# First message layer of a graph network: the layer norm's roots one turn sooner, its scaling at the end of that turn

**Profiler page.** One profiled execution on the slowest core, in us unless ns is written; L12 is line 12 of the kernel. 1 busy time (PEld: TensorE's weight loads), 2 busy tenths in 40 slices (PEclk: granted clock), 3 DMA queues, 4 the chain that ended last, 5 costly groups with the idle time before them and its releaser, 6 DMA issues. The chain is left out here.

```text
span 2316.6 us, 27610 instructions
## 1 busy us (share of the span) xinstructions
PE 1524.3 (66%) x7560; PEld 1072.9 (46%) x7560; DVE 1207.9 (52%) x2798; ACT 909.1 (39%) x2322; POOL 1141.7 (49%) x1100
## 2 busy tenths in 40 slices
PE   3876010128888845777787779999979999533331
PEld 1442000114344414666666657777758777422221
DVE  5776611149999944444444423434445555554541
ACT  4995000006888852222222214444424444222221
POOL 1000135325887867777100017777127777167675
PEclk9998555557889886766766769999979999655555
DMA  6990211117888844322100016777746666599983
GB/s 177 329 425 23 35 17 18 18 42 230 268 267 266 266 138 129 41 41 39 22 14 14 15 41 176 185 187 189 183 115 220 211 206 206 205 317 320 324 317 123
DMA packets 191786, 368.37 MB, mean 159 GB/s; under 512 B 101855, under 2 KB 116070, under 8 KB 188072
## 3 DMA queue, kind: packets, MB, share of 16 engines
q1 hardware_dynamic: 134708, 333.40, 44.1%
q0 software_dynamic: 36768, 23.08, 6.9%
q10 hardware_dynamic: 20179, 10.35, 1.6%
HBM read 191.61 MB, written 212.40 MB: 174 GB/s over the span
## 5 line engine op out<-in xcount | busy, mean ns | idle before, releaser
L1758 POOL DMA_INDIRECT slot_s<-slot_rows,slot_from_i x392 | 395.8, 1010 | 467.2 <-POOLq L1745 348.4
L1907 PE MATMUL p_sums<-p_hot,slot_s 128*66 128x256 f32 x784 | 293.0, 462 | 123.2 <-DVE p_hot L1801 120.1
L1259 POOL DMA_INDIRECT slot_g<-node_floats,slot_node_i x198 | 251.6, 1271 | 124.3 <-issue 63.1
L2132 POOL DMA_INDIRECT out<-slot_g,slot_node_i x198 | 198.2, 1001 | 131.7 <-SPq L2049 67.0
L1856 ACT ACTIVATE p_turn<-p_sums 66x512 f32<-66x512 f32 x196 | 116.1, 593 | 366.3 <-PE p_sums L1908 365.5
L1908 PE MATMUL p_sums<-ident,slot_g 128*66 128x128 f32 x1176 | 258.4, 306 | 0.0
L1754 POOL DMA_INDIRECT slot_s<-node_floats,slot_src_i x196 | 191.4, 977 | 68.9 <-issue 59.4
L1908 PEld LDWEIGHTS p_sums<-ident,slot_g 128*66 128x66 f32 x1176 | 182.0, 160 | 88.5 <-issue 46.5
L1918 PEld LDWEIGHTS p_prod<-slot_slot_w,p_turn 66*128 66x128 f32 x1188 | 194.0, 224 | 48.2 <-issue 45.9
L2086 PE MATMUL fr_ps<-ident,slot_s 128*128 128x128 f32 x392 | 96.2, 428 | 180.5 <-ACT slot_s L2074 180.5
L1813 DVE TENSOR_TENSOR slot_g<-p_r,slot_share 128x128 f32<-128x128 f32 x297 | 86.7, 292 | 230.4 <-ACT p_r L1864 230.2
(11 more groups left out here) (436 smaller groups left out, 3127.0 us busy)
## 6 DMA issues: line engine op xcount, KB each, us to landing
p_z<-z_units SPq DMA_DIRECT2D x98, 512.0 KB, 5.4
z_units<-p_z SPq DMA_DIRECT2D x98, 512.0 KB, 3.3
node_floats<-zero SPq DMA_DIRECT2D x21, 1232.0 KB, 32.2
node_floats<-slot_s SPq DMA_DIRECT2D x49, 528.0 KB, 5.0
slot_s<-node_floats SPq DMA_DIRECT2D x49, 528.0 KB, 6.7
slot_s<-x_rows SPq DMA_DIRECT2D x49, 512.0 KB, 4.1
z_units<-ds_z SPq DMA_DIRECT2D x49, 512.0 KB
slot_s<-z_units SPq DMA_DIRECT2D x49, 512.0 KB, 5.3
```

Of the source, the lines that this page charges most:

```text
L1259: pool.indirect_dma_start(out=slots.g[:, n, :], out_offset=None, in_=net.rows[:, :], in_offset=bass.IndirectOffsetOnAxis(ap=slots.node_i[: ...
L1758: pool.indirect_dma_start(out=slots.s[:, t, 0:GW], out_offset=None, in_=table[:, :], in_offset=bass.IndirectOffsetOnAxis(ap=slots.from_i[: ...
L1907: nc.tensor.matmul(view[:, j, :, :], slots.s[:, 2 * p + j, :], hot[p % HOTS][:, j, :, :], start=True, stop=False)
L2132: pool.indirect_dma_start(out=out[:, :], out_offset=bass.IndirectOffsetOnAxis(ap=slots.node_i[:, n:n + 1], axis=0), in_=slots.g[:, n, 0:F] ...
```

**Starting point.**

| | us |
|---|---|
| median of 3 runs | 2318.06 (2304.87 to 2322.78) |
| the profiled execution's own time | 2318.74 |
| its span | 2316.6 |
| TensorE busy | 1524.3 (66%) |
| VectorE busy | 1207.9 (52%) |
| ScalarE busy | 909.1 (39%) |
| GpSimd busy | 1141.7 (49%) |
| the layer norm's roots, first and last start | 873.4 and 1349.8 |

**Computes.**

```python
h = jnp.maximum(_layernorm(x, axis=-1), 0.0)      # 100000 nodes x 64
x = x + hypergraph_conv_network(h, edge_index)    # two convolutions, 25000 edges
h = jnp.maximum(_layernorm(x, axis=-1), 0.0)      # the layer norm of this case
x = x + gcn_network(edge_index, h)                # three layers:
#   _gcn_conv: h = x @ W; norm = dinv[src] * dinv[dst]
#              agg = segment_sum(h[src] * norm, dst) + dinv^2 * h + b
#   relu, then batch norm over all nodes

def _layernorm(x, axis=-1, eps=1e-05):
    m = jnp.mean(x, axis=axis, keepdims=True)
    v = jnp.var(x, axis=axis, keepdims=True)
    return (x - m) / jnp.sqrt(v + eps)
```

**Modification.** The root of a job stands in ScalarE's program one turn after its squares, where it stood two turns after. VectorE's `vector` is called twice a turn: at the start for the sum of squares of the job before and the centring of the new one, and at the end, behind the one-hots, the parts and the rows, for the scaling of the job whose root was taken in the same turn. The scaling stood at the start of the turn after that one, behind the centring.

```diff
-    def vector(self, dve, step, p):
+    def vector(self, dve, step, p, late):
...
-        for n in self.starting(p):
-            centre(n)
-        for n in self.starting(p - 2):
-            apply(n)
-        for n in self.starting(p - 1):
-            variance(n)
+        if late:
+            for n in self.starting(p - 1):
+                apply(n)
+        else:
+            for n in self.starting(p - 1):
+                variance(n)
+            for n in self.starting(p):
+                centre(n)
 
     def scalar(self, act, p):
         nc, m, net = self.nc, self.m, self.net
-        for n in self.starting(p - 2):
+        for n in self.starting(p - 1):
...
                     if norm:
-                        norm.vector(dve, step, p + lag)
+                        norm.vector(dve, step, p + lag, False)
                     if 0 <= p < PAIRS:
                         hots(p)
                     if 2 <= p < PAIRS + 2:
                         parts(p - 2)
                     if 3 <= p:
                         rows(p - 3)
+                    if norm:
+                        norm.vector(dve, step, p + lag, True)
```

**Effect.** The kernel now needs 6.8% less time.

The changed kernel takes 2161.47 us, the median of 4 runs (2145.04 to 2166.82); the kernel before takes 2318.78 us beside it. The ratio is 0.932, with a 95% interval of 0.9256 to 0.9383: 157 us less, where 98 us less were forecast.

The account below looks back on a forecast made before the run. The wait for the root was taken to bound the first message layer; two pairs go from 9.06 to 7.2 us, saving 90 us over about 48 double turns, plus perhaps 10 us of clock: 2220 us, range 2175 to 2275.

Parts of the forecast that it names:

- The mechanism: First message layer: root waits behind the previous turn's relus, draining the pipeline; VectorE idles 6.52 us, TensorE 2.15 us.
- The slow outcome: Gaps remain in every double turn, clock falls to its low level: about 2340 us; slower by over 1%, chance 0.03.
- The cost in the new loop: The next job's centring, between scaling and next one-hots, adds 1.4 us with the gap to the loop.
- the term for one pair on TensorE: First message layer: TensorE's own part 3.4 us a pair, about 3.1 us of sums and products without its gram.
- the clock's share: Granted clock, 0.69 in the layer, should rise a little as gaps shorten: perhaps 10 us more saved.
- the 7.2 forecast: New loop for two pairs: one pair's work, two relus, root to next sums and centring, 7.2 us.
- 2.06 + 1.4: In the new loop, 2.06 us from the root's start to the next sums, plus 1.4 us of centring.
- two of 0.28: Two ScalarE relus of 0.28 us each, counted in the new loop.
- The floor of 6.7 us for two pairs on TensorE: TensorE's own work for two pairs, 9.06 - 2.35 = 6.7 us; the new loop stands just above it.
- The 90 us forecast for it: Shorter loop in the first message layer saves 1.9 us in each of about 48 double turns: 90 us.
- one pass of 9.06 us: Time for two pairs in the kernel before, from 1209.10 to 1218.16, the base for the 1.9 us saving.

**Why the direction was right and the size too small.**

**The main cause.** The change gained 157 us (ratio 0.932). About 57 us are the shorter wait chain itself, priced at the full clock, and about 100 us are TensorE's clock, which stayed low with the gaps that the kernel before left in TensorE's work and rose when they were filled. Extra products that keep TensorE busy in the gap show the split. The kernel before with its gap filled, and every instruction of its own left in its place, went from 2309.39 to 2191.46 us at a granted clock of 1.00 where it was 0.69: 118 us from the clock alone. The changed kernel with its gap filled took 2134.62 us at the same clock. The two differ by 57 us; the rest of the gain, 157 - 57, is clock. That it is less than 118 us fits the changed kernel's clock without the filling, 0.86 to 0.93.

**The mechanism was named rightly.** The forecast said that ScalarE's root stood behind the relus of a second pair, which drained the pipeline once per double turn (two turns, one of which begins a layer-norm job), and that one turn sooner leaves TensorE a pair to sum meanwhile. VectorE's wait for the root fell from 250.1 us over the layer to 83.3, and TensorE's wait for the one-hots from 120 to 63. With the root's move alone the kernel took 2090.32 us, with the scaling's move alone 2331.03: the root's place is the part that gains. The slow outcome that the forecast allowed for, gaps that stay and a clock that falls to its low level throughout, did not come: the clock rose.

**The cost in the new loop was named rightly too.** The centring, 1.4 us, stands between the scaling and the next one-hots: in one double turn of the changed kernel it runs from 1106.97 to 1108.37 us and the one-hots start at 1108.29 as it ends. That place is pure cost. The kernel that moves only the root keeps the centring ahead of the scaling, where it runs while ScalarE gets to the root, and is another 62 us faster than the whole change, by the ratios (0.932 - 0.9053, of 2318.78 us; the medians, 2161.47 and 2090.32, come from different chips). Some of the 62 us is clock, which is 1.00 there. The changed kernel with its gap filled has 1.00 too, and is 44 us slower (2134.62 against 2090.32).

**The step that failed is the term for one pair on TensorE, and with it the clock's share.** The forecast took 3.4 us a pair, 3.1 without the gram (the last product of a pair), from a double turn that ran partly at the low clock, and left it nearly unchanged: the clock was to rise a little, for "perhaps 10 us more", where about 100 us came from it. In a double turn of the changed kernel at the high clock, the sums and products of one pair take 2.4 us (1102.45 to 1104.8), and the loop 6.31 us instead of the 7.2 forecast. The other terms held: from the root's start to the next sums 3.6 us (1105.17 to 1108.76), where 2.06 + 1.4 were forecast; the relu before the root costs 0.33 us where two of 0.28 were put down. The floor of 6.7 us for two pairs on TensorE was too high for the same reason: with the root's move alone TensorE is 96% busy at the full clock and a double turn takes 4.8 to 5.5 us. So the time of the busy engine was treated as given, when it was in part an effect of the gaps that the wait for the root left.

**The loop's gain alone was misread the other way, and that was luck.** The 90 us forecast for it were 1.9 us in each of about 48 double turns, and the 1.9 us per double turn came from one pass of 9.06 us. At one clock the two loops are 7.2 to 7.4 us and 6.2 to 6.3 us, 1.0 to 1.1 us apart, which over about 48 gives 50 us beside the 57 measured. So 90 + 10 us stood for what was 57 + 100, and the loop's share, put too high, hid part of the clock's. And 9.06 us was one of the shorter double turns: the mean was 9.5 us, with some of 11 us. From there to the mean of 6.6 us after the change it is 2.9 us, and 50 intervals of that give 147 of the layer's 154 us.

**Clock, as the traces show it.** TensorE ran 128x256 sums at 1.06 us for two where the granted clock was at 1.2 GHz and at 0.59 us where it was at 2.4 GHz. Gaps of 1.9 to 2.4 us in front of the sums, one per double turn, went with a clock of 0.67 to 0.72, and gaps of 1.2 to 1.3 us, in double turns of 6.6 us, with 0.86 to 0.93. The kernel before with its gap filled kept 1.0 to 1.3 us of idle time in its 7.2 to 7.4 us and ran at 1.00. The Trainium skill, in "TensorE: Matmul & The Clock Gate", section "What's actually happening", says that the throttled level is the default and that activity releases it; the trace agrees, since added products alone, whose results nobody reads, raised the clock from 0.69 to 1.00.

**What to carry to other kernels.**

Where an in-order engine's instruction is needed early by others, look at what stands ahead of it in that engine's own program: here one turn's difference in the place of a 0.3 us root was worth 219 us by itself (2309.39 to 2090.32). Measure the halves of a change apart: the other half cost 62 us here. When a gap in front of TensorE recurs and the granted clock there is low, price the change at the durations of the high clock, and take a stretch at that clock from the trace instead of the mean; if the clock comes back only in part, as here, the gain stays under that. A few added products in the gap tell what the clock costs before anything is rearranged.

**What the hardware showed that was not expected.**

With the scaling moved alone, TensorE's gap was 3.6 to 3.7 us in each 10.2 us, longer than the 1.9 to 2.4 us gaps of before, and the clock was higher: 0.82 to 0.84 from 900 to 1300 us, against 0.67 to 0.72. This is one run. And gaps of 1.0 to 1.3 us left the filled kernel of before at 1.00, where the changed kernel with gaps of 1.2 to 1.3 us had 0.86 to 0.93. So the length of the gap does not order the clock by itself in these runs. What does was not tried, and stays open.
